# Scores of pair 0 before the turned chunk, a turn inside pair 1's product, and three loads cut in two

## The diff under test

`scores(0, 2)` moves ahead of `turn_ctx`, and on VectorE the copy of the turned chunk moves behind `shift(0)`. `scores(1, 2)` moves behind `pv(0, 1)`. The product `pv(1, 2)` is cut in two, with `turn_x(0)` between the halves. Chunk 2 of `ctxN` of both pairs is loaded in two transfers, each with a semaphore of its own, for which the layout of `ctxN` becomes (block, sequence) in place of (sequence, block); the first weight block is loaded as its `up` and its `down` half. The turned attention output of pair 0 is copied by VectorE instead of ScalarE. The shared bias `sb2` leaves `rows` and becomes a ninth row of `b2`, multiplied by a row of ones in `combT`, so GpSimd's addition into `acc` is gone and the first `take_y` adds to `X1` directly.

```diff
--- before.py
+++ after.py
@@ -72,7 +72,7 @@
         WvT, Wo, cols = mats2[:, 0:P], mats2[:, P:2 * P], mats2[:, 2 * P:]
         bv_c, nw_c = (cols[:, i:i + 1] for i in range(2))
         rwT, b1 = cols[:, 2:2 + NE], cols[:, 2 + NE:]
-        b2 = sb("b2_sb", [NE, D])
+        b2 = sb("b2_sb", [NX, D])
         w = sb("w_sb", [P, NX, 2 * HID])
 
         ident = sb("ident_sb", [P, P])
@@ -87,14 +87,14 @@
         X = sb("X_sb", [T2, NP, D])
         XB = sb("XB_sb", [T2, NP, D])
         ctxT = sb("ctxT_sb", [P, NP, SC, 2, SN])
-        ctxN = sb("ctxN_sb", [P, NP, SC, 2, KPC, D])
+        ctxN = sb("ctxN_sb", [P, NP, SC, KPC, 2, D])
         bq_rep = sb("bq_rep_sb", [P, P])
         bv_rep = sb("bv_rep_sb", [P, P])
         Wqk = sb("Wqk_sb", [P, P + 2])
         Wk_bq = sb("Wk_bq_sb", [P, 1])
         Wvo = sb("Wvo_sb", [P, D])
-        rows = sb("rows_sb", [T2, 4 * D])
-        bo_bc, g0_bc, beta_bc, sb2_bc = (rows[:, i * D:(i + 1) * D] for i in range(4))
+        rows = sb("rows_sb", [T2, 3 * D])
+        bo_bc, g0_bc, beta_bc = (rows[:, i * D:(i + 1) * D] for i in range(3))
         bvo_bc = sb("bvo_bc_sb", [T2, D])
         a1 = sb("a1_sb", [T2, NP, D])
         xn0 = sb("xn0_sb", [T2, NP, D])
...
@@ -154,7 +154,9 @@
         mats1_in, mats2_in, rows_in, b2_in = sem("mats1_in"), sem("mats2_in"), sem("rows_in"), sem("b2_in")
         x_in, mask_in = sem("x_in"), sem("mask_in")
         ctxT_here = [[sem(f"ctxT_here{p}{c}") for c in range(SC)] for p in range(NP)]
-        ctxN_here = [[sem(f"ctxN_here{p}{c}") for c in range(SC)] for p in range(NP)]
+        ctxN_here = [[sem(f"ctxN_here{p}{c}") for c in range(SC - 1)] for p in range(NP)]
+        last_ctxN_here = [[sem(f"last_ctxN_here{p}{h}") for h in range(2)] for p in range(NP)]
+        w2_in = sem("w2_in")
         w_in = [sem(f"w_in{e}") for e in range(NX)]
         out_sent = sem("out_sent")
 
...
@@ -189,6 +191,12 @@
 
             def load_ctxN(p, c):
                 sp.dma_start(ctxN[:, p, c, :, :, :], ctx[p, c]).then_inc(ctxN_here[p][c], 16)
+
+            def load_last_ctxN(p):
+
+                for h in range(2):
+                    i = slice(h * KPC // 2, (h + 1) * KPC // 2)
+                    sp.dma_start(ctxN[:, p, SC - 1, i, :, :], ctx[p, SC - 1, :, i]).then_inc(last_ctxN_here[p][h], 16)
 
             def load_w(e):
                 sp.dma_start(w[:, e, :], w_d[e]).then_inc(w_in[e], 16)
@@ -200,12 +208,15 @@
             load_ctxT(1, 1)
             load_ctxT(1, 2)
             load_ctxN(0, 0)
-            load_ctxN(0, 2)
+            load_last_ctxN(0)
             sp.dma_start(mats2[:, :], mats2_d).then_inc(mats2_in, 16)
             sp.dma_start(rows[:, :], rows_d).then_inc(rows_in, 16)
-            for c in range(SC):
-                load_ctxN(1, c)
-            for e in range(NX):
+            load_ctxN(1, 0)
+            load_ctxN(1, 1)
+            load_last_ctxN(1)
+            sp.dma_start(w[:, 0, 0:HID], w_d[0, :, 0:HID]).then_inc(w_in[0], 16)
+            sp.dma_start(w[:, 0, HID:], w_d[0, :, HID:]).then_inc(w2_in, 16)
+            for e in range(1, NX):
                 load_w(e)
             sp.wait_ge(out_made, 1)
             sp.dma_start(ov[0], fin[:, 0, :]).then_inc(out_sent, 16)
@@ -244,7 +255,6 @@
                 pool.tensor_tensor(rs1[:, p:p + 1], ve1[:, p:p + 1], mneg[0:T2, 0:1], ALU.pow).then_inc(a_rstd, 1)
                 pool.wait_ge(x1_stat, p + 1)
                 pool.tensor_tensor(rs2[:, p:p + 1], ve2[:, p:p + 1], mneg[0:T2, 0:1], ALU.pow).then_inc(x1_rstd, 1)
-                pool.tensor_tensor(acc[:, p, :], X1[:, p, :], sb2_bc, ALU.add).then_inc(acc_set, 1)
 
         @block.tensor
         def _(pe):
@@ -301,19 +311,21 @@
                     last = tr(S[p][c][0:KP, i * P:(i + 1) * P], probs[:, p, k * KP:(k + 1) * KP], ident[:, :])
                 last.then_inc(p_turned, 1)
 
-            def pv(p, c):
+            def pv(p, c, i0=0, i1=KPC):
                 if (p, c) == (0, 1):
                     pe.wait_ge(nat_act, 1)
                     pe.wait_ge(nat_dve, 1)
-                else:
+                elif c < SC - 1:
                     pe.wait_ge(ctxN_here[p][c], 16)
-                for i in range(KPC):
+                for i in range(i0, i1):
+                    if c == SC - 1 and i % (KPC // 2) == 0:
+                        pe.wait_ge(last_ctxN_here[p][i // (KPC // 2)], 16)
                     k = c * KPC + i
                     for b in range(2):
                         last = mm(OM[p][b * HALF:(b + 1) * HALF, 0:D], PT[:, p, k, b * HALF:(b + 1) * HALF],
-                                  ctxN[0:KP, p, c, b, i, :], start=(c == PV_ORDER[p][0] and i == 0),
+                                  ctxN[0:KP, p, c, i, b, :], start=(c == PV_ORDER[p][0] and i == 0),
                                   stop=(c == PV_ORDER[p][-1] and i == KPC - 1))
-                if c == PV_ORDER[p][-1]:
+                if c == PV_ORDER[p][-1] and i1 == KPC:
                     last.then_inc(pv_done, 1)
 
             def turn_o(p):
@@ -363,19 +375,17 @@
             mask_scores(1, 2)
             make_cq()
             scores(0, 1)
+            scores(0, 2)
             pe.wait_ge(cq_made, 1)
             turn_ctx()
-            scores(0, 2)
             scores(1, 0)
             scores(1, 1)
             turn_probs(0, 0)
             turn_probs(0, 1)
             turn_probs(0, 2)
+            pe.wait_ge(pT_act, 1)
+            pv(0, 1)
             scores(1, 2)
-            pe.wait_ge(pT_act, 1)
-            pe.wait_ge(nat_act, 1)
-            pe.wait_ge(nat_dve, 1)
-            pv(0, 1)
             pe.wait_ge(pT_dve, 1)
             pv(0, 0)
             pe.wait_ge(pT_dve, 2)
@@ -393,8 +403,9 @@
             pe.wait_ge(pT_act, 3)
             pv(1, 1)
             pe.wait_ge(pT_act, 4)
-            pv(1, 2)
+            pv(1, 2, 0, KPC // 2)
             turn_x(0)
+            pv(1, 2, KPC // 2, KPC)
 
             def up(n):
                 e, p0, p1 = JOBS[n // MC]
@@ -416,6 +427,8 @@
                 if e == SPLIT + EARLY and m == 0:
                     pe.wait_ge(y_taken, NP * SPLIT)
                 pe.wait_ge(relued, n + 1)
+                if n == 0:
+                    pe.wait_ge(w2_in, 16)
                 for p in range(p0, p1):
                     h = H[:, n % HR, (p - p0) * T2:(p - p0 + 1) * T2]
                     w2 = w[:, e, HID + m * D:HID + (m + 1) * D]
@@ -501,21 +514,20 @@
                 act.wait_ge(p_turned, p * SC + c + 1)
                 copy(PT[:, p, c * KPC:(c + 1) * KPC, :].rearrange("k c t -> k (c t)"), S[p][c][0:KP, :]).then_inc(pT_act, 1)
 
-            def take_o(p):
-                act.wait_ge(o1_turned, p + 1)
-                copy(o1T[:, p * T2:(p + 1) * T2].rearrange("d (b i) -> d b i", i=SQ),
-                     S[p][0][:, 0:P].rearrange("d (b h) -> d b h", h=HALF)[:, :, 0:SQ]).then_inc(o1T_made, 1)
+            def take_o():
+                act.wait_ge(o1_turned, 2)
+                copy(o1T[:, T2:T].rearrange("d (b i) -> d b i", i=SQ),
+                     S[1][0][:, 0:P].rearrange("d (b h) -> d b h", h=HALF)[:, :, 0:SQ]).then_inc(o1T_made, 1)
 
             def take_x(p):
                 act.wait_ge(xn_turned, p + 1)
                 A(xT[:, p * T2:(p + 1) * T2], S[p][2][:, 0:T2], ACT.Copy, scale=nw_c).then_inc(xT_made, 1)
 
             act.wait_ge(nat_turned[0], 1)
-            copy(ctxN[0:KP, 0, 1, 0, :, :].rearrange("k i d -> k (i d)"), nat_bank[0][0:KP, :]).then_inc(nat_act, 1)
+            copy(ctxN[0:KP, 0, 1, :, 0, :], nat_bank[0][0:KP, :].rearrange("k (i d) -> k i d", d=D)).then_inc(nat_act, 1)
             exps(0)
             copy_pT(0, 1)
             exps(1)
-            take_o(0)
             copy_pT(1, 0)
             copy_pT(1, 1)
             copy_pT(1, 2)
@@ -528,7 +540,7 @@
                 b = e * MC + n % MC
                 A(H[:, n % HR, 0:(p1 - p0) * T2], UB[n % UR][:, 0:(p1 - p0) * T2], ACT.Relu, bias=b1[:, b:b + 1]).then_inc(relued, 1)
                 if n == 1:
-                    take_o(1)
+                    take_o()
                 if n == TURN_AT:
                     take_x(1)
                 if n == ROUTE_AT:
@@ -562,6 +574,7 @@
             V.memset(zeros[:, :], 0.0).then_inc(zeros_set, 1)
             V.memset(xn0T[:, :, :, SQ:HALF], 0.0).then_inc(gaps_set, 1)
             V.memset(mrow[:, :], 0.0).then_inc(mrow_set, 1)
+            V.memset(combT[:, :], 1.0).then_inc(ones_set, 1)
 
             dve.wait_ge(x_in, 16)
             for p in range(NP):
@@ -634,19 +647,18 @@
 
             def take_y(e, p):
                 bank, i = y_slot(e, p)
-                dve.wait_ge(acc_set, p + 1)
                 V.scalar_tensor_tensor(out=acc[:, p, :], in0=bank[0:T2, i * D:(i + 1) * D], scalar=comb[:, p, e:e + 1],
-                                       in1=acc[:, p, :], op0=ALU.mult, op1=ALU.add).then_inc(y_taken, 1)
+                                       in1=(acc if e else X1)[:, p, :], op0=ALU.mult, op1=ALU.add).then_inc(y_taken, 1)
 
```

(20 more changed lines are left out.)

## The computation

```python
def _layernorm(x, eps=1e-05):
    m = mean(x); v = mean((x - m) ** 2)
    return (x - m) / sqrt(v + eps)

# x (32, 56, 128), ctx (32, 1500, 128), mask (32, 1, 1500), all f32 but the mask
def xattn(Q, K, V, pad_mask):
    q, k, v = Q @ Wq + bq, K @ Wk + bk, V @ Wv + bv
    scores = where(pad_mask == 0, -1e9, q @ k.T / sqrt(128))
    return _layernorm(softmax(scores) @ v @ Wo + bo) * g0 + beta0

def ffn(h):                       # 8 experts, top 2, hidden size 512
    n = h * rsqrt(mean(h * h) + 1e-08) * norm_weight
    shared = relu(n @ sw1 + sb1) @ sw2 + sb2
    probs = sigmoid(n @ router_w.T)
    w = top2(probs) / (sum(top2(probs)) + 1e-6)      # zero for the others
    eo[e] = relu(n @ ew1[e] + eb1[e]) @ ew2[e] + eb2[e]
    return shared + sum_e w[e] * eo[e]

x = x + xattn(_layernorm(x), ctx, ctx, mask)
out = x + ffn(_layernorm(x))
```

## Where the time went without the edit

| | |
|---|---|
| time, median of 3 runs | 65.45 us (65.21 to 67.06) |
| time of the profiled execution | 65.08 us |
| span of its slowest core | 63.3 us (all cores 62.5 to 63.3) |
| granted TensorE clock, every core | 1.000 |
| TensorE busy | 57.6 us, 91% of the span |
| ScalarE / VectorE / GpSimd busy | 30.9 / 27.6 / 7.8 us |
| moved by DMA | 11.25 MB |
| one chunk's scores, 4 matmuls (`scores`, L286) | 24 matmuls, 5.9 us in all |
| one turn of probabilities (L301) / product matmul (L313) | 285 / 274 ns each |

### Its profile

How to read it: one execution, slowest core, us unless ns; L and a number is a source line. 1 busy time by engine, 2 the same in 40 slices (tenths; PEclk the granted TensorE clock), 3 DMA queues, 4 the chain that set the end, 5 groups by cost and what they waited for, 6 DMA issues and landing times.

```text
span 63.3 us, 1276 instructions; the slowest of 8 cores (62.5 to 63.3 us)
## 1 busy us (share of the span) xinstructions
PE 57.6 (91%) x456; PEld 46.7 (74%) x456; DVE 27.6 (44%) x94; ACT 30.9 (49%) x82; POOL 7.8 (12%) x23
## 2 busy tenths in 40 slices
PE   3985999998799999969999999999999999999940
PEld 1223437531659779938999999999999999799930
DVE  3228804469758356740763078200882062000830
ACT  0612431123930948026688968886555555525500
POOL 5817000000000503230125000000000000000000
DMA  0594989999999999999999994000000000000002
GB/s 0 110 213 144 323 243 308 328 296 291 357 313 287 339 349 331 336 323 329 305 334 336 308 344 166 10 0 0 10 0 0 0 0 0 0 0 0 0 0 72
DMA packets 3709, 11.25 MB, mean 178 GB/s; under 512 B 428, under 2 KB 1028, under 8 KB 3704
## 3 DMA queue, kind: packets, MB, share of 16 engines
q1 hardware_dynamic: 3408, 10.97, 55.6%
q10 hardware_dynamic: 296, 0.22, 1.4%
HBM read 11.07 MB, written 0.11 MB: 177 GB/s over the span
## 4 chain that ended last, share of the span: by engine, by line
PE 75%; DVE 8%; DMA 6%; issue 3%; POOL 2%; ACT 2%; DVEq 0%; POOLq 0%
PE S_ps L410 23%; PE O_ps L428 17%; PE S_ps L286 6%; PE S_ps L428 6%; DMA X_sb<-in_x_dram 6%; PE O_ps L313 4%; PE S_ps L301 3%; PE S_ps L423 2%; PE S_ps L261 2%; PE O_ps L294 2%; PE O_ps L269 1%; ACT probs_sb L497 1%; PE S_ps L325 1%; DVE pmax_sb L584 1%; PE S_ps L448 1%
## 5 line engine op out<-in xcount | busy, mean ns | idle before, releaser
L529 ACT ACTIVATE H_sb<-S_ps,mats_sb 128x112 f32<-128x112 f32 (+1 forms) x52 | 20.2, 389 | 11.3 <-PE S_ps L410 9.3
L410 PE MATMUL S_ps<-xT_sb,w_sb 128*128 128x112 f32 (+1 forms) x104 | 22.7, 302 | 0.4 <-ACT xT_sb L511 0.4
L428 PE MATMUL O_ps<-w_sb,H_sb 128*112 128x128 f32 x96 | 17.3, 276 | 0.0
L410 PEld LDWEIGHTS S_ps<-xT_sb,w_sb 128*128 128x128 f32 x104 | 15.6, 191 | 0.6 <-ACT xT_sb L511 0.6
L428 PEld LDWEIGHTS O_ps<-w_sb,H_sb 128*112 128x112 f32 x96 | 13.4, 177 | 0.3
L638 DVE SCALAR_TENSOR_TENSOR acc_sb<-O_ps,comb_sb,acc_sb 112x128 f32<-112x128 f32 x12 | 4.2, 349 | 6.2 <-PE O_ps L428 5.8
L497 ACT ACTIVATE probs_sb<-S_ps,nbias_sb 128x500 f32<-128x500 f32 x6 | 4.0, 674 | 4.8 <-DVE nbias_sb L593 4.8
L286 PE MATMUL S_ps<-ctxT_sb,qT_sb 128*56 128x500 f32 x24 | 5.9, 597 | 0.0
L313 PEld LDWEIGHTS O_ps<-ctxN_sb,PT_sb 125*64 125x64 f32 x96 | 5.3, 137 | 0.7 <-issue 0.6
L584 DVE TENSOR_REDUCE pmax_sb<-S_ps 128x1 f32<-128x500 f32 x6 | 4.0, 674 | 3.9 <-PE S_ps L286 3.8
L313 PE MATMUL O_ps<-ctxN_sb,PT_sb 125*64 125x128 f32 x96 | 5.6, 274 | 0.0
(11 more groups left out here) (104 smaller groups left out, 53.0 us busy)
## 6 DMA issues: line engine op xcount, KB each, us to landing
w_sb<-in_w_dram SPq DMA_DIRECT2D x9, 512.0 KB, 19.0
ctxT_sb<-in_ctxT_dram SPq DMA_DIRECT2D x6, 500.0 KB, 9.6
ctxN_sb<-in_ctx_dram SPq DMA_DIRECT2D x5, 512.0 KB, 15.1
rows_sb<-in_rows_dram SPq DMA_DIRECT2D x1, 224.0 KB, 14.4
mats_sb<-in_mats_dram SPq DMA_DIRECT2D x1, 151.0 KB, 13.6
mats_sb<-in_mats_dram ACTq DMA_DIRECT2D x1, 129.0 KB, 3.8
X_sb<-in_x_dram SPq DMA_DIRECT2D x1, 112.0 KB, 3.5
out_dram<-fin_sb SPq DMA_DIRECT2D x1, 56.0 KB, 1.6
```

The lines of the kernel that those rows point to most:

```text
L410: mm(UB[n % UR][:, 0:(p1 - p0) * T2], w[:, e, m * P:(m + 1) * P], xT[:, p0 * T2:p1 * T2], start=True, stop=True)\
L428: last = mm(bank[0:T2, i * D:(i + 1) * D], h, w2, start=(m == 0), stop=(m == MC - 1))
L529: A(H[:, n % HR, 0:(p1 - p0) * T2], UB[n % UR][:, 0:(p1 - p0) * T2], ACT.Relu, bias=b1[:, b:b + 1]).then_inc(relued, 1)
```

## Measured

New time over old: 0.994, so faster.

| | before | after |
|---|---|---|
| time, median of 12 runs each | 65.3 us | 64.81 us |
| ratio after to before, 95% interval | | 0.994 (0.9916 to 0.9963) |
| time of the profiled execution | 65.08 us | 64.62 us |
| span of its slowest core | 63.3 us | 62.9 us |
| spans of all cores | 62.5 to 63.3 us | 61.7 to 62.9 us |

The account below looks back on a forecast made before the run. TensorE was taken to bound the kernel: a chain through softmax and layer norm up to the first expert, then full to the end. 65.45 us less 0.75 is 64.7, with a small rest 64.6; range 64.0 to 65.3.

Parts of the forecast that it names:

- the 0.75 us that the sum took off: First `up` product: predicted to start near 27.6 us instead of 28.38, taken off 65.45 us to give 64.7.
- The turns start as soon as the scores are through: Turns of pair 0's probabilities: start near 15.6 us instead of 16.16, need about 1.5 us, end 1.1 us earlier.
- Pair 0's product waits 0.25 us for ScalarE's copy: `pv(0, 1)` waits some 0.25 us for its copy, leaving about 0.8 us gained at the end of pair 0's product.
- The copy of pair 0's attention output on VectorE keeps it from queuing behind the exponentials: Output's copy, at 22.65 us before: no longer queued behind ScalarE's exponentials, so projection and layer norm keep the 0.8 us.
- The turn of the normed tokens starts 0.8 us earlier: `turn_x(0)`, behind the layer norm: can start near 26.8 us instead of 27.62.
- The second half of pair 1's product hides ScalarE's 0.35 us copy: Half product behind `turn_x(0)`: covers the 0.35 us of ScalarE's copy, so the first `up` starts near 27.6 us.
- The loads stay ahead of the experts: Weight loads: first half there by 26.8 us; later blocks, one per 1.6 us, just ahead of experts of 1.7 us.
- the small rest of 0.1 us: What the freed GpSimd and ScalarE may give, taking the forecast from 64.7 to 64.6 us.
- The way to slower: Halves in 2 KB rows at half rate: second weight block some 4 us later, time about 68 us; slower by over 2% 0.04.
- What the chain gains ahead of the first up product should come off the time: TensorE is full to the end behind its chain, so time gained ahead of the first `up` should shorten the whole.

## Review

### Why the forecast held, and where its sum did not

The forecast was 64.6 us in a range of 64.0 to 65.3, most likely within 2%; 64.81 us were measured, a ratio of 0.994 (0.9916 to 0.9963). The time fell by 0.39 us, about half of the 0.75 us that the sum took off. That 64.81 lies so near 64.6 is in part luck: the sum started from 65.45 us, the median of three runs, and twelve runs of the same kernel gave 65.3.

In what follows, the stretch is the time from a core's first scores to its first up product, the first of the experts. A turned chunk is a piece of the context as the scores read it, a natural chunk one as the product with the probabilities reads it; both are loaded.

- **The turns start as soon as the scores are through: right.** With the scores of pair 0's last chunk ahead of the chunk that is turned on TensorE, the exponentials are there in time. The wait of 0.59 us for them is gone, and the twelve turns of probabilities take 1.57 us in place of 2.02. On cores that wait for no load the turns began 6.79 us behind the first scores, against 7.45, and so ended 1.1 us earlier, as forecast.
- **Pair 0's product waits 0.25 us for ScalarE's copy: right,** 0.25 us on all cores. That wait comes with putting pair 1's last scores behind the first part of pair 0's product. With only pair 0's scores and VectorE's copy of the turned chunk moved, it does not arise, pair 0's product ends 0.33 us sooner, and the stretch was 18.55 us, 0.3 us shorter than with the whole change. The move of pair 1's scores was not run alone.
- **The copy of pair 0's attention output on VectorE keeps it from queuing behind the exponentials: of little weight.** It starts 0.36 us behind the turn that it waits for, and on ScalarE it started 0.41 us behind it before. What it would cost on ScalarE in the changed kernel was not run.
- **The turn of the normed tokens starts 0.8 us earlier: right.** It came 18.03 us behind the first scores on undisturbed cores, 18.90 before.
- **The second half of pair 1's product hides ScalarE's 0.35 us copy: true as a sentence, but worth nothing.** TensorE idles 0.47 us for the layer norm just ahead of that turn, and the half product, 0.59 us, nearly fits there. With the turn put back behind the whole product the kernel took 64.89 us, ratio 0.9941, and its shortest stretches were 18.81 us against 18.86. The first up product comes 0.8 us earlier because the layer norm's chain does.
- **The loads stay ahead of the experts: right.** No core waited for weights, and from the first up product to the start of the final addition it was 32.4 us before and after. So the small rest of 0.1 us that the sum expected from the freed GpSimd and ScalarE did not show there. The way to slower, halves in 2 KB rows at half the rate, did not come: the slowest core moved 333 GB/s between 20 and 30 us in either kernel. The Trainium skill, Perfetto Trace Analysis, section DMA Optimizations, says that DMAs below 2 KB have significant overhead per transfer, and that batching transfers of 2 KB into 4 or 8 KB can improve throughput dramatically. Between rows of 4 KB and the halves of 2 KB the trace shows no such difference.
- **"What the chain gains ahead of the first up product should come off the time": this step failed.** It looked at the landings of the weights and at one core. The turned context chunks land later on some cores than on others. Before, a late second chunk of pair 1 fell into the 0.59 us in which TensorE waited for the exponentials anyway: on two cores waits of 0.60 and 0.66 us for that chunk moved the turns by only 0.15 and 0.22 us. The change takes that slack away, and asks for pair 0's last chunk 1.2 us earlier besides (2.9 us behind the first scores, 4.1 before). On the core that ended last TensorE now waits 0.47 us for pair 1's second turned chunk, which moves the turns by 0.69 us, and its stretch is 19.55 us where the undisturbed cores have 18.86.

The cause of the measured time is then this: taking pair 0's last scores first shortens the path to the experts by 0.8 us on every core where the loads are there (19.66 to 18.86 us), and about half of it is lost on the slowest core, since TensorE now comes to chunks that haven't landed. Shown by this: with two turned chunks not loaded, and their scores taken from another chunk, no core waited for a load, all eight had 18.87 or 18.88 us, and the changed kernel took 64.04 us, ratio 0.9806 (0.9767 to 0.9846). The slowest core was then 0.28 us above the average one, against 0.65 with all loads. The kernel before gained only 0.3% when one chunk wasn't loaded (ratio 0.9971), and its eight cores then stood at 19.65 to 19.68 us. With two chunks left out of both kernels, cores at full clock took 62.75 us on average before the change and 62.02 after it: the 0.73 us that the chain promises.

What stays open is how much each landing costs by itself. With one chunk less the changed kernel took 64.65 us, ratio 0.9908 (0.9879 to 0.9937), and its last core still waited 0.67 us for pair 0's last chunk. Leaving chunks out brings the natural chunks earlier as well, and these held up cores of either kernel too, so the runs do not divide the loss between the two kinds.

### What to carry to other kernels

A wait that a reorder removes may have been the cover of another one: ask which transfer lands inside of it, and on the core where it lands last, before the whole wait is counted as gain. On several cores, measure from a common event, here the first scores, and look at the longest stretch; that of the typical core promises too much. A cut made to fill an engine's wait needs the wait to be at that place and nowhere just ahead of it.

### What the runs showed of the hardware

- The same load lands at quite different times. With the order of the turned chunks' loads unchanged, the second of pair 1 held TensorE up by 0.47 us on one core of the changed kernel and by 1.29 us on one core of the kernel with only pair 0's scores moved, and no wait for it shows on the seven others of either profile. With the turn put back behind the whole product, pair 0's last chunk held one core up by 0.86 us.
- The start scatters too: the first scores came between 7.58 and 9.01 us over the profiles at full clock, and the last core to end is not always the last to start.
- In the kernel before with two loads less, the granted clock of core 0 was 1.00 up to 22 us, with TensorE busy for 9.41 us of the 10 up to 20 us, 0.87 from 22 to 23 us and 0.81 from then to the end, while core 2, as busy, kept 1.00. Full speed is 2.4 GHz, the lower level 1.2 GHz; 0.81 is neither of them. Cores 0, 1, 6 and 7 were hit, two of each die, and their spans were about 70 us where the others had 62.4 to 63.1.
- The lower clock came to cores in pairs. In the six runs of that kernel it hit cores 0, 1, 6, 7; 2, 3, 6, 7; 0 to 3; 0, 1; 0 to 3 and 6, 7; and 2 to 5: never only one of 0 and 1, 2 and 3, 4 and 5, or 6 and 7. On that chip two of eleven runs of the kernel before, 71.76 and 73.22 us, had it on cores 0 to 3, and none of six of the changed kernel with two loads less. Why it came in every run of the one kernel stays open.
- The Trainium skill, TensorE: Matmul & The Clock Gate, section Seeing it yourself, tells of a third state besides the two levels, in which a peak-current limiter takes the whole die to 13/16 of full speed. The 0.81 of the trace agrees with this figure. The whole die was hit in some runs, but not in the profiled one, where cores 2 and 3 of one die and 4 and 5 of the other kept 1.000.
